# Transposes in the last stage of a graph network with experts: from TensorE to DMA transfers, with another order at the stage's start

### Which function is being tuned?

```python
def layer_gnn1(x, src, dst, ws0, wn0, b0, ws1, wn1, b1):      # 1250 nodes, D = 1024, 20000 edges
    deg = segment_sum(ones, dst, 1250);  deg_inv = 1 / maximum(deg, 1)
    def sage(h, W_self, W_neigh, b):
        mean = segment_sum(h[src], dst, 1250) * deg_inv[:, None]
        return h @ W_self + mean @ W_neigh + b
    return sage(relu(sage(x, ws0, wn0, b0)), ws1, wn1, b1)

def layer_ffn1(x, w_gate, w_up, w_down):                      # 1024 -> 512 -> 1024
    # bitlinear: rows of x rounded to 8 bits by their own maximum, weights to -1, 0, 1 by their mean
    gate = silu(bitlinear(x, w_gate)); up = bitlinear(x, w_up)
    return bitlinear(gate * up, w_down)

x = x + gnn0(layernorm(x), edges, W, b)                       # symmetric-normalised graph convolution
x = x + experts(layernorm(x), gate_w, w1, b1, w2, b2)         # 8 experts, top 2, gelu, softmax weights
x = x + layer_gnn1(layernorm(x), ...)                         # the tail begins here
x = x + layer_ffn1(layernorm(x), ...)
```

### What does the change do?

In the first loop of the tail, tiles 2 to 9 are no longer turned on TensorE and copied out by ScalarE: after `norm` of the next tile, ScalarE's queue issues one transposing DMA transfer from SBUF to SBUF (`move`, 128x2048 float16), with a semaphore for even and one for odd tiles; tiles 0 and 1 stay as they were. XT is laid out with the halves outermost, so that one transfer writes both. In the feed-forward part the two turns of tiles 0 to 8 are transposing transfers on the same queue (128x1024 and 128x512), and those of tile 9 stay on TensorE. At the seam, `leave(7, 1)` comes before `merge(0)` on VectorE, ScalarE issues only store 22 ahead of `norm(0)` and store 23 behind it, `put(0)` comes before the copy of the degree row, and `first` uses the two pairs of PSUM banks in the opposite order, with its two halves no longer parted by a turn.

```diff
--- before.py
+++ after.py
@@ -1279,7 +1279,7 @@
                         store(22)
                         store(23)
 
-                    ends["stores"] = last_stores
+                    ends["store"] = store
                     work(4)
                     act.wait_ge(fresh, 1)
                     passes = act.value_load(passes_i[0:1, 0:1], min_val=1, max_val=4)
@@ -1434,7 +1434,7 @@
                         leave(7, 1)
                         leave(7, 2)
 
-                    ends["leaves"] = last_leaves
+                    ends["leave"] = leave
                     work(4)
                     dve.wait_ge(fresh, 1)
                     passes = dve.value_load(passes_i[0:1, 0:1], min_val=1, max_val=4)
@@ -1483,7 +1483,7 @@
 
             with ExitStack() as c:
                 halves = BIG[:, 20480:45056].rearrange("p (s k b f) -> p s k b f", s=3, k=KD, b=2)
-                XT = BIG[:, 0:20480].rearrange("p (k a n) -> p k a n", k=KD, a=2)
+                XT = BIG[:, 0:20480].rearrange("p (a k n) -> p a k n", k=KD, a=2)
                 G1 = BIG[:, 0:20480].rearrange("p (j a f) -> p j a f", j=NT, a=2)
                 x16 = X.rearrange("p j d -> p (j d)").bitcast(F16)
                 G0 = x16.rearrange("p (j a f) -> p j a f", j=NT, a=2)
@@ -1528,6 +1528,7 @@
                     sem(f"t_{n}") for n in names.split())
                 fetched_in, w_in, x_st, x_ld, o_st = ([sem(f"t_{n}{r}") for r in range(4)] for n in "fetched_in w_in x_st x_ld o_st".split())
                 t_in = [sem(f"t_in{r}") for r in range(2)]
+                x_moved, q_moved, v_moved = ([sem(f"t_{n}{r}") for r in range(2)] for n in "x_moved q_moved v_moved".split())
 
                 def bank1(u):
 
@@ -1609,7 +1610,9 @@
 
 
                     pool.wait_ge(lo_ok, NT)
-                    pool.wait_ge(turned, 2 * NT)
+                    pool.wait_ge(turned, 4)
+                    for r in range(2):
+                        pool.wait_ge(x_moved[r], 16 * (NT // 2 - 1))
 
                     def magnitudes(i):
                         src, ks = tern_of(i)
@@ -1676,17 +1679,25 @@
                         act.wait_ge(n32_ok, j + 1)
                         if j >= 2:
 
-                            act.wait_ge(turned, 2 * j - 2)
+                            if j < 4:
+                                act.wait_ge(turned, 2 * j - 2)
+                            else:
+                                act.wait_ge(x_moved[j % 2], 16 * (j // 2 - 1))
                         act.activation(n16[:, j % 2, 0, :], n32[:, j % 2, :], ACT.Copy).then_inc(hi_ok, 1)
 
                     def put(j):
                         for a, done in ((0, put_hi), (1, put_lo)):
                             act.wait_ge(turned, 2 * j + 1 + a)
-                            act.activation(XT[:, :, a, j * P:(j + 1) * P], ps[:, 2 * (j % 2) + a, :].bitcast(F16).rearrange("p (k n) -> p k n", k=KD),
+                            act.activation(XT[:, a, :, j * P:(j + 1) * P], ps[:, 2 * (j % 2) + a, :].bitcast(F16).rearrange("p (k n) -> p k n", k=KD),
                                            ACT.Copy).then_inc(done, 1)
 
+                    def move(j):
+                        act.wait_ge(lo_ok, j + 1)
+                        act.dma_start_transpose(XT[:, :, :, j * P:(j + 1) * P].rearrange("p a k n -> p (a k) n"),
+                                                n16[:, j % 2, :, :].rearrange("p a d -> p (a d)")).then_inc(x_moved[j % 2], 16)
+
                     def first_hi(j):
-                        b = 4 + 2 * (j % 2)
+                        b = 6 - 2 * (j % 2)
                         act.wait_ge(g0_ok, j + 1)
 
                         act.wait_ge(x_st[j % 4], 16 * (j // 4 + 1))
@@ -1698,18 +1709,22 @@
                             act.wait_ge(t_sum, i)
                         act.activation(tern[i % 2], tern[i % 2], ACT.Abs, accum_out=wsum[:, i:i + 1]).then_inc(t_sum, 1)
 
-                    experts_.ends["stores"]()
+                    experts_.ends["store"](22)
+                    act.wait_ge(experts_.y_out, 24)
                     for j in range(NT + 2):
                         if j == 1:
-                            act.wait_ge(row_ok, 1)
-                            act.activation(degree_row[:, :], row_ps, ACT.Copy).then_inc(row_out, 1)
+                            experts_.ends["store"](23)
                             for s in range(2):
                                 act.wait_ge(experts_.stored[s], 16 * 12)
                             put(0)
+                            act.wait_ge(row_ok, 1)
+                            act.activation(degree_row[:, :], row_ps, ACT.Copy).then_inc(row_out, 1)
                         if j < NT:
                             norm(j)
-                        if 2 <= j <= NT:
-                            put(j - 1)
+                        if j == 2:
+                            put(1)
+                        if 3 <= j <= NT:
+                            move(j - 1)
                         if j >= 2:
                             first_hi(j - 2)
                         if j < 8:
@@ -1752,18 +1767,30 @@
 
                                 act.wait_ge(whole_ok, i - 1)
                             act.activation(n32[:, i % 2, :], XR[:, i % 4, :], ACT.Identity, bias=shift[:, i:i + 1], scale=rstd[:, i:i + 1]).then_inc(m32_ok, 1)
-                            act.wait_ge(q_turned, i + 1)
+                            if i < NT - 1:
+                                act.wait_ge(whole_ok, i + 1)
+                            else:
+                                act.wait_ge(q_turned, 1)
                             if i:
 
                                 act.wait_ge(up_ok, i)
-                            act.activation(qT[:, :, :], ps[:, 0, :].bitcast(F16).rearrange("p (k n) -> p k n", k=KD), ACT.Copy).then_inc(q_out, 1)
+                            if i < NT - 1:
+                                act.dma_start_transpose(qT[:, :, :], whole[:, :]).then_inc(q_moved[i % 2], 16)
+                            else:
+                                act.activation(qT[:, :, :], ps[:, 0, :].bitcast(F16).rearrange("p (k n) -> p k n", k=KD), ACT.Copy).then_inc(q_out, 1)
                         if n >= 2:
                             i = n - 2
-                            act.wait_ge(v_turned, i + 1)
+                            if i < NT - 1:
+                                act.wait_ge(v_whole, i + 1)
+                            else:
+                                act.wait_ge(v_turned, 1)
                             if i >= 2:
 
                                 act.wait_ge(down_ok, i - 1)
-                            act.activation(gT[:, i % 2, :, :], ps[:, 0, 0:HALF // 2].bitcast(F16).rearrange("p (k n) -> p k n", k=4), ACT.Copy).then_inc(v_out, 1)
+                            if i < NT - 1:
+                                act.dma_start_transpose(gT[:, i % 2, :, :], gq[:, i % 2, :]).then_inc(v_moved[i % 2], 16)
+                            else:
+                                act.activation(gT[:, i % 2, :, :], ps[:, 0, 0:HALF // 2].bitcast(F16).rearrange("p (k n) -> p k n", k=4), ACT.Copy).then_inc(v_out, 1)
 
                 @block.tensor
                 def _(pe):
@@ -1771,25 +1798,26 @@
                         pe.wait_ge(lo_ok, j + 1)
                         if j == 1:
                             pe.wait_ge(row_out, 1)
-                        for a, free in ((0, put_hi), (1, put_lo)):
-                            if j >= 2:
-                                pe.wait_ge(free, j - 1)
+                        for a in range(2):
                             to = ps[:, 2 * (j % 2) + a, :].bitcast(F16)
                             for k in range(KD):
                                 mm = pe.transpose(to[:, k * P:(k + 1) * P], n16[:, j % 2, a, k * P:(k + 1) * P], ident[:, :])
                             mm.then_inc(turned, 1)
 
                     def first(j, hs):
-                        pe.wait_ge(put_hi, j + 1)
-                        pe.wait_ge(put_lo, j + 1)
+                        if j < 2:
+                            pe.wait_ge(put_hi, j + 1)
+                            pe.wait_ge(put_lo, j + 1)
+                        else:
+                            pe.wait_ge(x_moved[j % 2], 16 * (j // 2))
                         if j == 0:
-                            pe.wait_ge(row_out, 1)
+                            pe.wait_ge(experts_.y_out, 24)
                         if j >= 2:
                             pe.wait_ge(g0_lo, j - 1)
                         for h in hs:
                             for k in range(KD):
                                 for a, b in ((0, 0), (0, 1), (1, 0)):
-                                    mm = pe.matmul(ps[:, 4 + 2 * (j % 2) + h, :], XT[:, k, a, j * P:(j + 1) * P], halves[:, h, k, b, :],
+                                    mm = pe.matmul(ps[:, 6 - 2 * (j % 2) + h, :], XT[:, a, k, j * P:(j + 1) * P], halves[:, h, k, b, :],
```

(41 more changed lines are left out.)

### Where does the old version spend its time?

How to read it: one execution, slowest core, us unless ns; L and a number is a source line. 1 busy time by engine, 2 the same in 40 slices (tenths; PEclk the granted TensorE clock), 3 DMA queues, 4 the chain that set the end, 5 groups by cost and what they waited for, 6 DMA issues and landing times.

```text
span 1255.7 us, 17110 instructions
## 1 busy us (share of the span) xinstructions
PE 1169.2 (93%) x6708; PEld 611.3 (49%) x6708; DVE 657.5 (52%) x1321; ACT 391.1 (31%) x506; POOL 148.4 (12%) x235
## 2 busy tenths in 40 slices
PE   3799999995799999997999999999999999999994
PEld 1344554553555555563454555555444444444441
DVE  7888885877255555566551522321444343453343
ACT  4333345543344443445542123231212021111110
POOL 3000000243000000015320000000000121112100
PEclk9999999998899999999999999999999999999996
DMA  7375223255898888757532114222132200010001
GB/s 277 93 244 181 68 68 132 84 219 218 268 298 262 240 261 265 256 179 251 174 115 84 34 34 129 73 67 67 43 101 77 100 1 34 34 67 34 34 17 47
DMA packets 109413, 164.20 MB, mean 131 GB/s; under 512 B 64666, under 2 KB 65050, under 8 KB 109328
## 3 DMA queue, kind: packets, MB, share of 16 engines
q1 hardware_dynamic: 56560, 99.41, 24.1%
q10 hardware_dynamic: 43744, 30.09, 8.0%
q0 software_dynamic: 9024, 33.56, 7.7%
HBM read 100.05 MB, written 48.11 MB: 118 GB/s over the span
## 4 chain that ended last, share of the span: by engine, by line
PE 68%; DMA 2%; DVE 2%; ACT 1%; POOL 1%; issue 1%; ACTq 0%; DVEq 0%; SPq 0%; POOLq 0%
PE ps_e L1336 9%; PE ps_t L1837 8%; PE ps_t L1867 8%; PE ps_t L1819 8%; PE ps_t L1792 8%; PE ps_e L1321 7%; PE ps_t L1886 7%; PE ps_t L1829 7%; PE ps_t L1906 3%; PE ps_t L1915 2%; DMA BIG<-results,slot_i 1%; DMA results<-BIG 1%; PE ps_t L1779 1%; ACTq L1210 0%; PE ps_t L1876 0%
## 5 line engine op out<-in xcount | busy, mean ns | idle before, releaser
L1336 PE MATMUL ps_e<-BIG 128*128 128x512 f16 (+1 forms) x576 | 125.8, 379 | 0.0
L1321 PE MATMUL ps_e<-BIG 128*128 128x336 f16 (+2 forms) x864 | 112.9, 293 | 4.1 <-ACT h L1202 3.3
L576 PE MATMUL ps_l<-BIG 128*128 128x512 f16 x480 | 112.9, 385 | 4.0 <-DVE BIG L728 3.9
L1367 DVE SCALAR_TENSOR_TENSOR BIG<-BIG 128x1024 f16<-128x1024 f32 x68 | 81.7, 1222 | 62.6 <-ACT BIG L1190 62.2
L1792 PE MATMUL ps_t<-BIG 128*128 128x512 f16 x480 | 106.6, 382 | 6.9 <-ACT BIG L1685 6.9
L1867 PE MATMUL ps_t<-BIG,X 128*128 128x512 f16 x480 | 105.2, 379 | 0.0
L1837 PE MATMUL ps_t<-BIG,X 128*128 128x512 f16 x480 | 103.9, 379 | 0.0
L1819 PE MATMUL ps_t<-BIG 128*128 128x512 f16 (+2 forms) x576 | 103.0, 340 | 0.0
L1321 PEld LDWEIGHTS ps_e<-BIG 128*128 128x128 f16 x864 | 80.2, 99 | 36.6 <-ACT h L1202 3.6
L1190 ACT ACTIVATE BIG<-BIG 128x1024 f16<-128x1024 f32 x68 | 69.0, 1048 | 76.7 <-issue 34.9
L1336 PEld LDWEIGHTS ps_e<-BIG 128*128 128x128 f16 (+1 forms) x576 | 60.0, 104 | 62.9
(11 more groups left out here) (243 smaller groups left out, 1442.1 us busy)
## 6 DMA issues: line engine op xcount, KB each, us to landing
BIG<-w SPq DMA_DIRECT2D x60, 512.0 KB, 5.3
xs<-BIG SPq DMA_DIRECT2D x3, 3584.0 KB, 13.0
X<-x SPq DMA_DIRECT2D x18, 512.0 KB, 7.5
results<-BIG ACTq DMA_DIRECT2D x16, 512.0 KB, 5.7
stage_t<-s SPq DMA_DIRECT2D x32, 256.0 KB, 3.3
rows<-BIG SPq DMA_DIRECT2D x10, 512.0 KB, 2.7
xres<-X ACTq DMA_DIRECT2D x10, 512.0 KB, 4.0
BIG<-xres SPq DMA_DIRECT2D x10, 512.0 KB, 3.3
```

The costliest lines, as they stand in the source:

```text
L576: mm = pe.matmul(h_ps[:, h, :], xT[:, j % 2, a, k, :], w[:, k, b, h * HALF:(h + 1) * HALF], start=bool(first and (j or i % 3 == 0)), stop= ...
L1321: mm = pe.matmul(h_ps[m % 2][:, some], w1s[:, k, b, f * P:(f + 1) * P], xT[:, e % 2, a, k, some], start=(k == 0 and a + b == 0), stop=(k = ...
L1336: mm = pe.matmul(y_ps(m)[:, h * HALF:(h + 1) * HALF], hT[:, a, k, at:at + n], w2s[:, k, b, h * HALF:(h + 1) * HALF], start=(k == 0 and a + ...
L1367: dve.scalar_tensor_tensor(lo_, src, WS, hi_, ALU.mult, ALU.subtract).then_inc(w_lo, 1)
```

### How fast was the old version?

| | |
|---|---|
| median of 3 runs | 1260.38 us (1259.24 to 1261.82) |
| the profiled execution | 1257.47 us, of which the span is 1255.7 us |
| PE busy | 1169.2 us (93% of the span) |
| DVE, ACT, POOL busy | 657.5, 391.1, 148.4 us |
| mean granted TensorE clock | 0.979 |
| DMA share of 16 engines, by stretch | 0.76 from 565 to 596 us, 0.51 to 628, 0.34 to 660, 0.22 to 691, 0.12 from 1050 to 1200 |

### What was expected?

TensorE was taken to bound the kernel from the tail's start. Turns removed (7.1 + 6.0 = 13.1 us) plus 2 us for the seam made 15 us off 1260.4 us: 1245.5 us, range 1240 to 1256.

### Did it help?

Change in run time: -0.75%.

The changed kernel takes 1250.73 us (median of 3 runs, 1246.99 to 1250.96) against 1260.38 us: ratio 0.9925, with a 95% interval of 0.9905 to 0.9944. It is faster by 9.6 us, inside the stated range, but 5 us short of the forecast gain. The profiled execution took 1250.73 us with a span of 1249.0 us, against 1257.47 us and a span of 1255.7 us.

The account below looks back on a forecast made before the run.

Parts of the forecast that it names:

- The feed-forward part, forecast at 6.0 us: Feed-forward part: nine pairs of turns leave TensorE, 9 x 0.67 = 6.0 us; both transfers, issued about 10 us early, stay hidden.
- The seam, forecast at 2 us: At the seam: the store that opened the gathers goes out some 5 us earlier; 2 us gained, an estimate.
- as the forecast feared: At the seam: store 23 goes out later and gates put(0) and the later gathers; no separate size given.
- hold by about 2 us: First loop: transferred data are there after some 8 us, TensorE wants them after 10.36 us; eight turns save 7.1 us.
- the strongest way to the other side: First loop: transfers take 13 us and more, eight tiles wait, time ends near 1268 us; chance of slower 0.06.
- TensorE was said to bound the kernel: From the tail's start: the chain of waits runs through TensorE's matmuls with hardly a gap, turns included.

### Why was the prediction right, and 5 us too hopeful?

The forecast was 1245.5 us and a range of 1240 to 1256; measured were 1250.73 us, a gain of 9.6 us where 15 were forecast. The main source of the gain is that the turns of the feed-forward part have left a saturated TensorE (6.1 us); the main cause of the shortfall is one late transfer in the first loop of the tail, which landed after 13.9 us and cost TensorE 4.5 us of waiting and 2.2 us of slow matmuls. That the time fell in the range owes something to the range's width.

- **The feed-forward part, forecast at 6.0 us, is the main source of the gain and came as forecast.** Nine pairs of turns (0.45 + 0.22 us each in the chain of waits) left a chain of back-to-back matmuls. The trace of the changed kernel has the part 6.1 us shorter; with those turns put back on TensorE and all else changed the kernel ran at 0.9975 of the time before instead of 0.9925, so they bring 6.3 us (uncertain by some 3 us).
- **The seam, forecast at 2 us, gave 1.9 us by itself** (the new order alone: 0.9985, interval 0.9972 to 0.9998, so 0.3 to 3.5 us). The 2 us were a guess, and that they came so close is partly luck. The mechanism was as told: the store of the second-last output is issued at 558.3 us instead of 563.6 us, and the gathers of tile 1, which had waited for it, at 564.2 us instead of 566.6 us. The other store, now later, did gate the copy of tile 0, as the forecast feared: ScalarE waited 3.7 us for it.
- **The step that failed: the transfers of the first loop were said to hold by about 2 us and to bring 7.1 us.** The forecast took 5.0 us, the median of the transposing transfers of the expert stage, for all eight. The median here was near that (6.0 us), and seven of the eight cost TensorE 0.2 us together. But the first of them, tile 2's, was issued among the gathers and took 13.9 us. Its time in hand was not what failed: it was issued 9.5 us before TensorE was ready, where the forecast had counted on 7.7 us (10.36 less 2.7); for a later tile the trace has the 7.6 us that were forecast (from 631.03 us to 638.65 us). TensorE waited 4.5 us for it, its granted clock fell to 0.50, and the next 144 matmuls took 2.2 us more than at full speed; in the profiled execution these 6.7 us took back nearly all of the 7.1 us. With these turns put back on TensorE the kernel ran at 0.9956, so over several runs the eight transfers brought about 3.9 us (uncertain by some 3 us) instead of 7.1.
- **The late transfer is slow by the gathers beside it.** With the gathers cut to a quarter of their rows, tile 2's transfer landed in 7.5 us, the wait was gone, the first stage of the tail took 132.2 us instead of 139.3 us, and the kernel ran at 0.9900 of the time before (0.9883 to 0.9917). The store of 512 KB just ahead on the same queue was still there, so it is not enough to make the transfer slow; no run kept the full gathers and left the store out. Turning tiles 2 and 3 on TensorE, which starts the transfers later, when less is under way, gave a stage of 133.5 us and a ratio of 0.9903, with nothing left out: the longest transfer was 7.9 us and the only wait for one 0.3 us. By these ratios the late transfer explains about 3 of the 5 us that are missing, uncertain by some 3 us. The kernel with the feed-forward turns put back has the same first loop and ran in the same group; its 1253.8 us less 6.1 us for those turns gives, as an estimate, 2.2 us for leaving tiles 2 and 3 on TensorE and 2.9 us for the smaller gathers. The rest lies within the uncertainty of the ratios and was not traced to a cause; one candidate is in the trace, 1.4 us of slow matmuls in the first tile, behind the wait of 2.9 us that the later store had its part in.
- **What the forecast called the strongest way to the other side did happen, to one tile of eight.** It named transfers of 13 us and more. A median hid it: the landing times of the expert stage's own transfers already went up to 8.3 us, and the stretch in which tile 2's falls (585 to 605 us) had its DMA engines 0.7 to 0.8 busy in the kernel before, the stretch of the later tiles 0.3 to 0.5.
- **The two parts of the change do not add up.** With the old seam kept and all the transfers in, the kernel ran at 0.9979: a gain of 2.6 us. So the new seam is worth 6.8 us beside the transfers and 1.9 us alone, a difference of 4.9 us with an uncertainty of some 3 us. In the longest of its twelve executions, the one that was traced, tile 2's transfer took 17.9 us and TensorE waited 12.1 us for it, 7.5 us longer than in the changed kernel. Of these, 3.6 us are a shorter lead (5.9 us from issue to need instead of 9.5) and 4.0 us a slower transfer; why it is slower still stays open. In the old order the merge of tile 1 came 2 us later and the first transfer 4 us later, counted from the last expert matmuls, but no run moved one of them alone.
- **One reading of the kernel before was too simple.** TensorE was said to bound the kernel from the tail's start. It does from 589.4 us of the span; before that it waited 9.3 us in all, and the chain ran through the last stores, the gathers and the sums on VectorE and GpSimd. That is the stretch in which the seam acts and from which the late transfer takes its traffic.
- **The size of the loss differs between executions.** Of three runs of the changed kernel one took 1246.99 us, and in a profiled execution with the same first loop the wait was 2.0 us and the stage took 5.1 us less (134.2 us against 139.3 us). The forecast had no term for that.

The Trainium skill's page "Trainium Kernel Development and Optimization" (Key Constraints) says that transfers issued from the SP, ACT and POOL queues all run on the same 16 DMA engines and interleave. The kernel with a quarter of the gathered rows agrees: fewer rows on GpSimd's queue made a transfer on ScalarE's queue land after 7.5 us instead of 13.9 us. The Trainium skill's page "Advanced Engine Details and Errata" (X-Bar Transpose (TRN2)) says that transposing transfers are as fast as regular ones. In this kernel they were not: of the 512 KB transfers of one loop and one queue, the plain stores landed in 2.6 us at best and 3.7 us in the median, the transposing ones in 4.3 and 6.0 us. The measurement decides here, with one limit: the stores go to DRAM and the transposing transfers stay in SBUF, and no run had a plain transfer from SBUF to SBUF.

### What carries over to other kernels?

When work goes from a saturated TensorE to DMA transfers, ask for each transfer, not for their median, when it is issued, what else is under way in that stretch and how much slack its reader has. The transfers of the feed-forward part, issued 11 to 14 us ahead in a quiet stretch (DMA share 0.1 to 0.3), gave the full price of the turns. Tile 2's, issued 9.5 us ahead in the busiest stretch (share 0.8 to 1.1), cost the eight of its loop about half of what they should have gained. Leaving two more tiles on TensorE, for 1.8 us of turns, still made the kernel 2.8 us faster by the ratios, uncertain by some 3 us. Look also for slow matmuls behind a wait on TensorE, but with no fixed price: behind the wait of 4.5 us they cost 2.2 us, behind one of 12.1 us 1.4 us, and behind one of 2.0 us nothing.

### What did the hardware show that was not expected?

- Transposing transfers of one size, 512 KB, landed after 4.3 to 17.9 us; with the gathers beside it cut to a quarter, the slowest one took 7.5 us. Plain stores of the same size went from 2.6 to 8.5 us in the changed kernel.
- The slowing is mutual: in the kernel before no gather of this loop took more than 7.6 us to land, in the changed kernel the longest took 13.9 us, and the DMA engines showed a busy share above 1 while they moved 145 to 177 GB/s, where the kernel before moved 281 GB/s from 585 to 595 us at a share of 0.80.
- With the old seam and all the transfers it went further: from 605 to 615 us the share was 1.19 and the rate 92 GB/s, while TensorE did nothing (us, busy us and instructions of PE, PEld, DVE, ACT and POOL, granted clock, DMA share, GB/s):

```profile
605.00:615.00 10.00, 0.00 (x0) 0.00 (x0) 2.94 (x3) 1.54 (x2) 0.96 (x1) 0.68 1.19 92
```
